# ScalarE seeds three PSUM banks in a fused convolution-and-diffusion kernel

## The chip, the cores and the metric

The kernel runs on one core of one Trainium2 chip. The metric is the device time of one execution in microseconds (us), as the median of several runs; lower is better. The changed kernel computes the same output as the kernel before.

## What is computed

The input x is 8 images of 128 rows, 128 columns and 256 channels, in float32. Layer 0 normalizes it in groups, and then works on every point:

```python
g  = relu(bn(dwconv3x3(h, wg)));  g1 = relu(bn(dwconv3x3(h, wg1)))
gy, gx = sobel(h)
Dx = 1/(gy*gy/4 + 1);  Dy = 1/(gx*gx/4 + 1)
ux = 0.5*(roll(g, 1, W) - roll(g, -1, W));  vy = 0.5*(roll(g1, 1, C) - roll(g1, -1, C))
Ax, Ay, Bx, By = g*DT, g1*DT, Dx*DT, Dy*DT;  E = (ux + vy)*DT
D  = 1/(1 + 2*Bx + 2*By)
for _ in range(5):
    prev = h
    h  = D*(c0*h0 - 2*E*h + cm_x*roll(h,1,W) + cp_x*roll(h,-1,W)
                          + cm_y*roll(h,1,C) + cp_y*roll(h,-1,C)) + D*2*DT*fsrc
    h0 = prev
x = x + relu(bn(h))
```

Layer 1 is a spectral convolution (a DFT along the channels, a Legendre transform along the rows of the image, a mixing of channels, and back), whose result is added to x.

## The kernel before

The program is a row of blocks, one after the other: statistics of x, a preparation of constants (`prep`), layer 0 (`layer0`), statistics again, then the three blocks of layer 1. The change touches `prep` for a few instructions and `layer0` for all the rest.

In `layer0` 128 partitions hold the image columns (W), and a unit is two image rows (`UR = 2`) by 256 channels, 512 float32 per partition. There are 512 units, and two of them, one pair, make a group of four rows that is loaded and stored at once. Each engine has its own program, written out by hand as one function `half(j, p)` per unit; p is j modulo 2 and chooses one of two buffers. A loop of 256 passes runs `half(2t+1, 1)` and `half(2t+2, 0)`. Within a half the engine works on several units: steps 1 to 3 of the iteration for unit j, steps 4 and 5 for unit j-1, the coefficients of unit j+1, and the convolution and the Sobel filter of unit j+2. Engines wait for each other by counting semaphores, and every engine runs its own list strictly in order.

What each engine does for one unit:

- TensorE: `turns` transposes blocks of input rows into the PSUM bank `turn`; `conv` opens the PSUM bank `cbank` with the batch-norm bias by one bf16 product (row_pick times conv_bias, 512 columns, L881) and adds 12 products of 32 output channels each; this is done for each half h of the channels. `sobel` is one product into `sbank`. `self_term` sums three products of 512 columns into `kbank`: part 0 (L904), part 1 (L906) and part 2 (L908, the identity matrix times b shifted by one channel). `shift_prev` and `shift_next` (L913, L918) move a coefficient by one partition through the same `kbank`. `accumulate(j, p, k)` adds all products of step k by transposing them onto `sum_bank` (L924), `turn_back` transposes the result back into `h_bank` (L961), and `turn_x` (L969) transposes the original rows into `turn`.
- VectorE: `products(j, p, k)` (L579) multiplies the coefficients by h (prod_c, prod_w, prod_self, and prod_old for steps 2 to 4), `denominator` makes pm, `coefficient` 1 to 8 make the coefficients (tnewton, rcp, xy, one_minus_d, minus_dab, co_self, co_src), `cross` makes co_cross. `last` (L579, x_tile) adds the rectified result out_turned and the `turn` bank into x1_tile. In the half with p = 0, `x1_statistics` (L683) follows it directly and reads both halves of x1_tile.
- ScalarE: it copies and rectifies what the others need: `block_rows` (L729), `f_copy` (L737), `convin_copy` (L754), `relu` (L761, out of cbank), `pads_ab` (L767, L768), `square` (L774), `reciprocal` (L786, L788), `shifted` (L800), `evacuate` (L804, sum_bank into h_turned), and `output` (L810, two instructions, sum_bank of step 5 into out_turned in SBUF).
- GpSimd (POOL): normalizes the next rows (`norm_scaled` makes s6 from x6, in the half with p = 1; then `norm_shifted`, `pair_sums`, `smoothed`, `differences`), and makes `old_sum` (prod_old plus co_src) and `start_term`. `norm_scaled` waits for pm_ready first, and then for x6_loaded, blocks_ready, f_ready and norm_step, since it overwrites the s6 from which ScalarE copies f.
- SyncE issues the loads of x and the store of x1_tile, which waits for x1_added.

The end of the ScalarE half, in the order of the program, is what the change rearranges most:

```python
shifted(j + 1, o, 0)
evacuate(j, p, 3)
shifted(j + 1, o, 1)
relu(j + 2, p, 1)
pads_ab(j + 2, p)
square(j + 2, p, 1)
block_rows(j + 3, o)      # next half begins: evacuate(j, p, 1); f_copy(j + 2, p)
```

The bank `turn` is used in turn by `turns(j+2, 0)`, `turns(j+2, 1)` and `turn_x(j-1)`.

Of the kernel before, what the change touches and what calls it, by code (L numbers as in the profile page):

```python
# [7 lines left out]
F32 = mybir.dt.float32  # L8
BF16 = mybir.dt.bfloat16
ALU = mybir.AluOpType  # L10
# [19 lines left out]
def shape_constants():  # L30
# [11 lines left out]
    for w in range(P):  # L42
# [11 lines left out]
        "ones": np.ones((P, P), np.float32),  # L54
        "row_pick": np.isin(i, (0, 32, 64)).astype(np.float32)[:, None] * np.ones((1, P), np.float32),
    }
# [35 lines left out]
def build(nc, x, wg, wg1, g_gamma, g_beta, g_mean, g_var, g1_gamma, g1_beta, g1_mean, g1_var,  # L92
# [13 lines left out]
    with ExitStack() as kernel_scope:  # L106
# [133 lines left out]
        with ExitStack() as scope:  # L240
            sb, ps, sem = alloc(scope)
            conv_w = sb("conv_w", [P, NB_, 3, 2, 2, CB])
            conv_bias = sb("conv_bias", [P, 2, 2, 2, HALF], BF16)
            row_pick = sb("row_pick", [P, P], BF16)
            norm_scale = sb("norm_scale", [P, B + 1, NLON])
# [5 lines left out]
            with ExitStack() as prep:  # L251
# [5 lines left out]
                tmp = sb2("bn_tmp", [P, 3, NLON])  # L257
                part = sb2("bias_part", [P, 3, 2, NLON], BF16)
                rest = sb2("bias_rest", [P, 2, NLON])
# [28 lines left out]
                def _(dve):  # L288
# [11 lines left out]
                    chain(nc.vector.memset(conv_w[:], 0.0))  # L300
                    chain(nc.vector.memset(conv_bias[:], 0.0))
                    chain(nc.vector.tensor_copy(row_pick[:], mat("row_pick")))
                    dve.wait_ge(loaded, 16 * LOADS)
# [29 lines left out]

                    chain(nc.vector.tensor_copy(part[:, 0], bn_bias[:, 0:2]))
                    chain(nc.vector.tensor_tensor(rest[:], bn_bias[:, 0:2], part[:, 0], ALU.subtract))
                    chain(nc.vector.tensor_copy(part[:, 1], rest[:]))
                    chain(nc.vector.tensor_tensor(rest[:], rest[:], part[:, 1], ALU.subtract))
                    chain(nc.vector.tensor_copy(part[:, 2], rest[:]))
                    for j in range(3):
                        q = slice(CB * j, CB * (j + 1))  # L340
                        for h in range(2):
                            for ro in range(2):
                                ins = nc.vector.tensor_copy(conv_bias[q, h, :, ro, :],
                                                            part[q, j, :, h * HALF:(h + 1) * HALF])
                        chain(ins)

# [61 lines left out]
            h_turned = [sb(f"h_turned{i}", turned_shape) for i in range(2)]  # L408
            out_turned = sb("out_turned", turned_shape)
            minus_04 = sb("minus_04", [P, 1])  # L410
# [11 lines left out]
                old_ready start_ready cross_done self_done shift_done shifted_ready f_ready f_scaled_ready  # L422
                x_turned x1_added x1_stats x1_stored padded mask_ready""".split()
            S = {k: sem(k) for k in names}
# [152 lines left out]
            def _(dve):  # L577
# [92 lines left out]

                def last(j, p):

                    if p == 0:
                        dve.wait_ge(S["x1_stored"], pair_of(j) * 16)
                    dve.wait_ge(out_ready[p], pair_of(j) * 2 + 2)
                    dve.wait_ge(S["x_turned"], j + 1)
                    tt(x1_tile[:, :, UR * p:UR * (p + 1)], out_turned[:], turn[:].rearrange("c (h r) w -> c h r w", h=2),
                       ALU.add, S["x1_added"])

                def x1_statistics(t):  # L680
# [6 lines left out]
                def half(j, p, previous=None):  # L687
# [37 lines left out]
            def _(act):  # L725
# [80 lines left out]
                def output(j, p):  # L806
                    act.wait_ge(accumulated[p], pair_of(j) * STEPS + STEPS)
                    act.wait_ge(S["x1_added"], j)
                    for h in range(2):
                        nc.scalar.activation(out_turned[:, h], sum_bank[p][:, h], ACT.Relu, scale=out_affine[:, 0, h:h + 1],  # L810
                                             bias=out_affine[:, 1, h:h + 1]).then_inc(out_ready[p], 1)

                def half(j, p, group, previous=True):

                    o = 1 - p
                    evacuate(j, p, 1)
                    f_copy(j + 2, p)
                    reciprocal(j + 1)
# [14 lines left out]
                    evacuate(j, p, 3)  # L833
                    shifted(j + 1, o, 1)
                    relu(j + 2, p, 1)
                    pads_ab(j + 2, p)
                    square(j + 2, p, 1)
                    block_rows(j + 3, o)

                nc.scalar.preload_act_table_set("natural_log_exp_and_others")  # L840
                for j in range(2):
                    block_rows(j, j)
                    mask_of(j, j, 0)
                    convin_copy(j, j, 0)
                    square(j, j, 0)
                    v_of(j, j)
                    convin_copy(j, j, 1)
                    square(j, j, 1)
                    relu(j, j, 0)
                    relu(j, j, 1)  # L850
                    pads_ab(j, j)
                    f_copy(j, j)
                    if j == 0:
                        f_scale(0, 0)
                        reciprocal(0)
                        old_coefficient(0, 0)
                        shifted(0, 0, 0)
                        shifted(0, 0, 1)
                block_rows(2, 0)
                half(0, 0, 1, previous=False)  # L860
                with act.Fori(0, NG) as t:
# [4 lines left out]
            def _(pe):  # L866
                def turns(j, h):
# [5 lines left out]
                    for g in range(4):  # L873
                        mm = nc.tensor.transpose(turn[:, g], blocks4[:, 4 * h + g].rearrange("p r c -> p (r c)"), mat("eye"))
# [21 lines left out]

                def self_term(j, q, parts=range(3)):

                    a, b = ab[:, 0, UR * q:UR * (q + 1)], ab[:, 1, UR * q:UR * (q + 1)]
                    if 0 in parts:  # L900
                        pe.wait_ge(S["pads_ab"], j * 2 + 2)
                        pe.wait_ge(S["relu_done"], j * 2 + 2)
                        pe.wait_ge(S["shifted_ready"], j * 2)
                        nc.tensor.matmul(kbank[:], mat("prev_minus_next"), a[:, :, inner], start=True, stop=False)  # L904
                    if 1 in parts:
                        nc.tensor.matmul(kbank[:], mat("minus_eye"), b[:, :, 2:NLON + 2], start=False, stop=False)  # L906
                    if 2 in parts:
                        nc.tensor.matmul(kbank[:], mat("eye"), b[:, :, 0:NLON], start=False, stop=True).then_inc(S["self_done"], 1)  # L908

# [54 lines left out]
                def turn_x(j, p):  # L964
                    pe.wait_ge(S["x2_loaded"], pair_of(j) * 16 + 16)
                    pe.wait_ge(S["convin_ready"], j * 2 + 8)
                    for h in range(2):
                        for r in range(UR):
                            mm = nc.tensor.transpose(turn[:, UR * h + r], x2[:, UR * p + r, h * HALF:(h + 1) * HALF], mat("eye"))  # L969
                    mm.then_inc(S["x_turned"], 1)  # L970

                def half(j, p, previous=True):
# [27 lines left out]
                    sobel(j + 2, p, 1)  # L1000

                for j in range(2):
                    turns(j, 0)
# [5 lines left out]
                    if j == 0:  # L1009
                        self_term(0, 0)  # L1010
                        shift_prev(0, 0)
# [336 lines left out]
```

## Time and profile before

| what | value |
|---|---|
| median of 3 runs | 19002.92 us (19001.92 to 19003.64) |
| the profiled execution, its own time | 19009.84 us |
| its span, first to last instruction | 19008.0 us |
| mean granted TensorE clock | 0.920 of full speed |
| PE busy | 17786.7 us, 94% of the span |
| DVE busy | 15228.4 us, 80% |
| ACT busy | 7711.3 us, 41% |
| POOL busy | 6747.1 us, 35% |

Busy is the time in which an engine has an instruction under way. An instruction can begin before the one ahead of it has ended, so the sum of durations can be larger than the busy time, and the distance between two starts is what an instruction costs its engine. A share over the whole span mixes blocks with different limits; `layer0` alone runs from about 0.6 ms to about 15.3 ms of the span. In the rows PE is the TensorE matmul queue, PEld its weight loads, DVE VectorE, ACT ScalarE, POOL GpSimd. Buffer numbers are left out of names (h_turned is h_turned0 or h_turned1, x_tile is x1_tile, s is s6, q is q2).

### The profile page before, as it was taken

The numbers are of one execution on the slowest core, as the hardware profiler recorded it, in microseconds if no ns is written. First come the engines' busy times: TensorE is split into PE (matmuls) and PEld (weight loads), VectorE is DVE, ScalarE is ACT, GpSimd is POOL, SyncE is SP. The second block draws the span as 40 slices with busy tenths as digits, with TensorE's granted clock in tenths as the row PEclk, the third lists the DMA queues.
The fourth block names the chain that finished last, engine by engine and source line by source line (L and its number), as shares of the span: only waits on it lengthen the run. The fifth ranks groups of instructions, "written<-read, shape, count | busy, mean of one in ns | idle before, by whom it ended". The sixth has DMA issues, their size and how long they took to land. (4 is left out here: it accounts for less than half of the span.)

```text
span 19008.0 us, 370546 instructions
## 1 busy us (share of the span) xinstructions
PE 17786.7 (94%) x124807; PEld 15303.5 (81%) x125834; DVE 15228.4 (80%) x20080; ACT 7711.3 (41%) x14158; POOL 6747.1 (35%) x3601
## 2 busy tenths in 40 slices
PE   6799999999999999999999999999999988877788
PEld 5688888888888888888888888888888878877766
DVE  7899999999999999999999999999999931100033
ACT  0344444444444444444444444444444432200033
POOL 0344444444444444444444444444444410000011
PEclk9899999999999999999999999999999965555589
DMA  8000000000000001000000000000000023344367
GB/s 291 29 31 31 33 33 31 32 34 31 31 32 34 31 31 35 31 31 32 34 31 31 32 34 31 32 34 31 31 32 34 31 82 96 97 117 112 114 249 275
DMA packets 894534, 1149.54 MB, mean 60 GB/s; under 512 B 38000, under 2 KB 762992, under 8 KB 894192
## 3 DMA queue, kind: packets, MB, share of 16 engines
q1 hardware_dynamic: 857648, 1015.01, 16.4%
q0 software_dynamic: 36864, 134.23, 1.7%
q8 instruction: 14, 0.23, 0.0%
q14 instruction: 8, 0.07, 0.0%
HBM read 880.66 MB, written 268.44 MB: 60 GB/s over the span
## 5 line engine op out<-in xcount | busy, mean ns | idle before, releaser
L493 POOL TENSOR_TENSOR prod_old<-prod_old,co_src 128x512 f32<-128x512 f32 x1537 | 2173.0, 1414 | 3598.3 <-DVE minus_dab L582 2303.6
L886 PE MATMUL cbank<-conv_w,convin 128*128 128x128 f32 x24720 | 3093.7, 275 | 53.9
L886 PEld LDWEIGHTS cbank<-conv_w,convin 128*128 128x128 f32 x24720 | 3003.4, 192 | 38.7 <-issue 0.7
L924 PE MATMUL sum_bank<-mats,prod_c 128*128 128x128 f32 x20504 | 2686.6, 274 | 119.2 <-DVE prod_c L579 119.2
L924 PE MATMUL sum_bank<-mats,prod_w 128*128 128x128 f32 x20504 | 2686.3, 274 | 17.2
L579 DVE TENSOR_TENSOR prod_c<-co_cross,h_bank 128x1020 f32<-128x1020 f32 (+1 forms) x4100 | 2625.8, 681 | 0.0
L804 ACT COPY h_turned<-sum_bank 128x512 f32<-128x512 f32 x2051 | 1200.8, 585 | 3351.4 <-PE sum_bank L924 3351.4
L924 PEld LDWEIGHTS sum_bank<-mats,prod_c 128*128 128x128 f32 x20504 | 2296.6, 141 | 240.3 <-DVE prod_c L579 240.1
L579 DVE TENSOR_TENSOR prod_w<-co_cross,h_bank 128x1024 f32<-128x1024 f32 x2050 | 2483.3, 1211 | 0.0
L924 PEld LDWEIGHTS sum_bank<-mats,prod_w 128*128 128x128 f32 x20504 | 2295.4, 141 | 137.9 <-DVE prod_w L579 137.9
L493 POOL TENSOR_TENSOR s<-x,norm_scale 128x1536 f32<-128x1536 f32 x258 | 889.9, 3449 | 2442.1 <-ACT f L737 1883.9
L961 PEld LDWEIGHTS h_bank<-mats,h_turned 128*128 128x128 f32 x8204 | 971.2, 142 | 871.1 <-ACT h_turned L804 451.8
L924 PE MATMUL sum_bank<-mats,prod_self 128*128 128x128 f32 x10252 | 1538.6, 273 | 0.0
L1235 POOL DMA_DIRECT2D y<-sy_out x256 | 192.8, 753 | 3476.7 <-DVE sy_out L1329 3457.8
L579 DVE TENSOR_TENSOR prod_self<-co_self,h_bank 128x512 f32<-128x512 f32 x2050 | 1390.5, 678 | 0.0
L579 DVE TENSOR_TENSOR prod_old<-co_old,h_bank 128x512 f32<-128x512 f32 x1538 | 1047.6, 681 | 255.0 <-PE sum_bank L924 255.0
L961 PE MATMUL h_bank<-mats,h_turned 128*128 128x128 f32 x8204 | 1248.4, 275 | 0.0
L579 DVE TENSOR_TENSOR co_cross<-xy,minus_dab 128x1024 f32<-128x1024 f32 x1028 | 1211.6, 1220 | 0.0
L924 PEld LDWEIGHTS sum_bank<-mats,prod_self 128*128 128x128 f32 x10252 | 1200.9, 141 | 0.0
L493 POOL TENSOR_TENSOR s<-s,norm_bias 128x1536 f32<-128x1536 f32 x258 | 893.5, 3463 | 858.4 <-DVE co_cross L579 858.3
L1175 PE MATMUL obank<-spec,wl 128*128 x4096 | 890.9, 377 | 325.4 <-DMA wl<-in_L_conv_weights 311.2
L1175 PEld LDWEIGHTS obank<-spec,wl 128*128 128x128 f32 x4096 | 889.3, 310 | 327.1 <-issue 327.1
(153 smaller groups left out, 30794.7 us busy)
## 6 DMA issues: line engine op xcount, KB each, us to landing
x<-in_x SPq DMA_DIRECT2D x515, 512.0 KB, 4.2
stat_rows<-in_x SPq DMA_DIRECT2D x256, 512.0 KB, 4.9
x_scratch<-x_tile SPq DMA_DIRECT2D x256, 512.0 KB, 2.6
an_rows<-x_scratch SPq DMA_DIRECT2D x256, 512.0 KB, 3.8
wl<-in_L_conv_weights SPq DMA_DIRECT2D x16, 8192.0 KB, 55.7
sy_rows<-x_scratch SPq DMA_DIRECT2D x256, 512.0 KB, 6.1
y<-sy_out POOLq DMA_DIRECT2D x256, 512.0 KB, 6.8
x<-in_x SPq DMA_DIRECT2D x518, 128.0 KB, 3.7
```

The source lines that it names most:

```text
L493: nc.gpsimd.tensor_tensor(out, a, b, op).then_inc(done, 1)
L579: nc.vector.tensor_tensor(out, a, b, op).then_inc(done, 1)
L804: nc.scalar.copy(h_turned[p][:], sum_bank[p][:]).then_inc(evacuated[p], 1)
L886: mm = nc.tensor.matmul(cbank[:, :, :, g4 * CB:(g4 + 1) * CB], convin[:, g, dx:dx + P], conv_w[:, g, dx], start=False, stop=(g4 == NB_ // ...
L924: mm = nc.tensor.matmul(bank[:, h, r], tile[:, r, h * HALF:(h + 1) * HALF], mat(through), is_transpose=True, start=(start and h == 0 and r ...
L961: mm = nc.tensor.transpose(h_bank[p][:, r, h * HALF:(h + 1) * HALF], h_turned[p][:, h, r], mat("eye"))
L1175: mm = nc.tensor.matmul(obank[l][c][:, m].rearrange("p s b -> p (s b)"), wl[i][:, :, l, 2 * m + c], part, start=True, stop=True)
L1235: pool.dma_start(y_rows[:, bass.ds((t * NR + i) * RG, RG), :], out[i][:]).then_inc(stored[i], 16)
```

## The change

1. The bias of the convolution is no longer a TensorE product. ScalarE copies conv_bias (now float32, on all partitions) into `cbank` (`bias_seed`), right after the `relu` that empties the bank, and all conv products add onto it. The preparation that split the bias into three bf16 parts, and the matrix row_pick, are gone.
2. Part 2 of `self_term` is no longer a TensorE product: ScalarE copies that slice of ab into `kbank` (`self_seed`), after `pads_ab`, and the products of parts 0 and 1 add onto it. The very first unit keeps its three products.
3. `output` writes the rectified result into `turn` (PSUM) in place of out_turned (SBUF), and `turn_x` adds the transposed x onto it, so `turn_x` now waits for `output`. The sum is then copied by ScalarE from `turn` to x1_tile (`x1_copy`), behind the second `shifted` and ahead of the second `relu`. VectorE's `last` is gone; `x1_statistics` stays on VectorE, and waits for the ScalarE copy.
4. `f_copy` stands ahead of `evacuate(j, p, 1)` instead of behind it. `block_rows` stays on ScalarE where it was.

The core of the diff:

```diff
+                def bias_seed(j, h):
+
+                    act.wait_ge(S["cbank_open"], 1)
+                    act.wait_ge(S["relu_done"], j * 2 + h)
+                    nc.scalar.copy(cbank[:], conv_bias[:, h]).then_inc(S["bias_set"], 1)
+
+                def self_seed(j, q):
+
+                    act.wait_ge(S["pads_ab"], j * 2 + 2)
+                    act.wait_ge(S["shifted_ready"], j * 2)
+                    nc.scalar.copy(kbank[:], ab[:, 1, UR * q:UR * (q + 1), 0:NLON]).then_inc(S["self_seeded"], 1)
+
+                def x1_copy(j, p):
+                    if p == 0:
+                        act.wait_ge(S["x1_stored"], pair_of(j) * 16)
+                        act.wait_ge(S["x1_stats"], pair_of(j) * 2)
+                    act.wait_ge(S["x_turned"], j + 1)
+                    nc.scalar.copy(x1_tile[:, :, UR * p:UR * (p + 1)], turn[:].rearrange("c (h r) w -> c h r w", h=2)).then_inc(S["x1_added"], 1)
...
                 def output(j, p):
                     act.wait_ge(accumulated[p], pair_of(j) * STEPS + STEPS)
-                    act.wait_ge(S["x1_added"], j)
+                    act.wait_ge(S["convin_ready"], j * 2 + 8)
                     for h in range(2):
-                        nc.scalar.activation(out_turned[:, h], sum_bank[p][:, h], ACT.Relu, scale=out_affine[:, 0, h:h + 1],
+                        nc.scalar.activation(turn[:, UR * h:UR * (h + 1)], sum_bank[p][:, h], ACT.Relu, scale=out_affine[:, 0, h:h + 1],
                                              bias=out_affine[:, 1, h:h + 1]).then_inc(out_ready[p], 1)
...
                     o = 1 - p
+                    f_copy(j + 2, p)
                     evacuate(j, p, 1)
-                    f_copy(j + 2, p)
...
                     relu(j + 2, p, 0)
+                    bias_seed(j + 2, 1)
                     if previous:
                         output(j - 1, o)
...
                     shifted(j + 1, o, 1)
+                    if previous:
+                        x1_copy(j - 1, o)
                     relu(j + 2, p, 1)
+                    bias_seed(j + 3, 0)
                     pads_ab(j + 2, p)
+                    self_seed(j + 2, p)
                     square(j + 2, p, 1)
                     block_rows(j + 3, o)
...
                         pe.wait_ge(S["convin_ready"], j * 2 + h + 1)
-                        pe.wait_ge(S["relu_done"], j * 2 + h)
-                        nc.tensor.matmul(cbank[:].rearrange("p k r c -> p (k r c)"), row_pick[:],
-                                         conv_bias[:, h].rearrange("p k r c -> p (k r c)"), start=True, stop=False, skip_group_check=True)
+                        pe.wait_ge(S["bias_set"], j * 2 + h + 1)
...
                     pe.wait_ge(S["x2_loaded"], pair_of(j) * 16 + 16)
-                    pe.wait_ge(S["convin_ready"], j * 2 + 8)
+                    pe.wait_ge(out_ready[p], pair_of(j) * 2 + 2)
...
-                    self_term(j + 1, o, (1, 2))
+                    self_term(j + 1, o, (1,))
...
                     coefficient(j + 1, o, 8)
                     if previous is not None:
-                        last(j - 1, o)
                         if o == 1:
                             x1_statistics(previous)
```

What this does to the order of instructions is seen at two places. The first is the end of VectorE's half with p = 0. Before:

```order
L582 SCALAR_TENSOR_TENSOR co_src<-one_minus_d,f_scaled 128x512 [waits old_summed1]
L579 TENSOR_TENSOR x_tile<-out_turned,turn 128x2x256 [waits x_turned,out_ready1]
L683 ISA [waits x1_added]
L683 BN_STATS stats<-x_tile 128x6
L683 ISA
L683 BN_STATS stats<-x_tile 128x6
```

And in the changed kernel:

```order
L568 SCALAR_TENSOR_TENSOR co_src<-one_minus_d,f_scaled 128x512 [waits old_summed1]
L660 ISA [waits x1_added]
L660 BN_STATS stats<-x_tile 128x6
L660 ISA
L660 BN_STATS stats<-x_tile 128x6
```

The addition has left VectorE, and x1_added, for which the statistics wait, is now given by ScalarE.

The second place is the end of a ScalarE half with the start of the next (co_cross<-kbank is `shifted`, ab<-cbank is `relu`, q<-sbank is `square`, blocks<-s is `block_rows`). Before:

```order
L800 COPY co_cross<-kbank 128x512 [waits shift_done]
L761 ACTIVATE ab<-cbank 128x2x2x128 [waits coef_step,conv_done]
L767 COPY ab<-ab 128x2 [waits relu_done]
L768 COPY ab<-ab 128x2
L774 ACTIVATE q<-sbank 128x512 [waits coef_step,sobel_done]
L727 ISA
L728 REGISTER_ALU [waits norm_step]
L729 COPY blocks<-s 128x1024 [waits turned]
L803 ISA
L804 COPY h_turned<-sum_bank 128x512 [waits accumulated0]
L734 ISA
L737 COPY f<-s 128x512 [waits norm_step,start_ready,products_done0]
```

And in the changed kernel:

```order
L750 COPY x_tile<-turn 128x2x256 [waits x_turned,x1_stats]
L756 ACTIVATE ab<-cbank 128x2x2x128 [waits coef_step,conv_done]
L736 REGISTER_ALU [waits cbank_open]
L737 COPY cbank<-conv_bias 128x512 [waits relu_done]
L762 COPY ab<-ab 128x2 [waits relu_done]
L763 COPY ab<-ab 128x2
L743 COPY kbank<-ab 128x512 [waits shifted_ready,pads_ab]
L769 ACTIVATE q<-sbank 128x512 [waits coef_step,sobel_done]
L703 ISA
L705 COPY blocks<-s 128x1024 [waits turned,norm_step]
L710 ISA
L713 COPY f<-s 128x512 [waits norm_step,start_ready,products_done0]
```

Three full-size copies (x_tile, cbank, kbank) now stand ahead of the last `square`, and f is copied before the first sum is evacuated.

## Rows read from the trace of the kernel before

**Rows 1.** Windows: stretch, its length, busy by engine, TensorE clock, DMA share, GB/s.

```profile
8000.95:8028.29 27.34, 26.71 (x205) 23.04 (x206) 26.41 (x37) 12.42 (x23) 11.86 (x6) 1.00 0.15 48
8028.29:8058.37 30.08, 29.98 (x219) 25.24 (x220) 29.32 (x39) 14.54 (x27) 13.59 (x7) 1.00 0.04 17
```

**Rows 2.** Timeline, VectorE: start, duration, and the wait in brackets.

```profile
8000.95 1.28 DVE L579 TENSOR_TENSOR prod_c<-co_cross,h_bank 128x1020 f32<-128x1020 f32 x2
...
8008.86 1.22 DVE L579 TENSOR_TENSOR prod_w<-co_cross,h_bank 128x1024 f32<-128x1024 f32 x1
...
8028.29 1.28 DVE L579 TENSOR_TENSOR prod_c<-co_cross,h_bank 128x1020 f32<-128x1020 f32 x2
...
8036.38 1.21 DVE L579 TENSOR_TENSOR prod_w<-co_cross,h_bank 128x1024 f32<-128x1024 f32 x1
...
8045.23 0.68 DVE L579 TENSOR_TENSOR x_tile<-out_turned,turn 128x512 f32<-128x512 f32 x1
...
8046.05 1.29 DVE L683 BATCH_NORM_STATS2 stats<-x_tile 128x512 f32 x2
...
8050.29 0.69 DVE L582 SCALAR_TENSOR_TENSOR pm<-q,v 128x512 f32<-128x512 f32 x1
...
8058.37 1.28 DVE L579 TENSOR_TENSOR prod_c<-co_cross,h_bank 128x1020 f32<-128x1020 f32 x2
```

**Rows 3.** Timeline, TensorE: around the two kinds of product that go.

```profile
8004.35 0.60 PE L924 MATMUL sum_bank<-mats,prod_self 128*128 128x128 f32 x4
8005.00 1.50 PE L886 MATMUL cbank<-conv_w,convin 128*128 128x128 f32 x12
...
8029.19 1.02 PE L908 MATMUL kbank<-ab,mats 128*128 128x512 f32 x2
8030.05 0.60 PE L961 MATMUL h_bank<-mats,h_turned 128*128 128x128 f32 x4
8030.49 0.60 PE L874 MATMUL turn<-mats,blocks 128*128 128x128 f32 x4
```

**Rows 4.** Timeline, all engines: from the fifth sum to pm, first stretch.

```profile
8011.69 1.02 ACT L810 ACTIVATE out_turned<-sum_bank,out_affine 128x256 f32<-128x256 f32 x2 [2.78 <-PE sum_bank L924]
...
8012.35 0.60 PE L969 MATMUL turn<-mats,x 128*128 128x128 f32 x4
...
8017.82 1.02 PE L918 MATMUL kbank<-co_cross,mats 128*128 128x512 f32 x2
...
8018.89 0.58 ACT L800 COPY co_cross<-kbank 128x512 f32<-128x512 f32 x1 [0.28 <-PE kbank L918]
...
8020.70 0.60 ACT L761 ACTIVATE ab<-cbank 128x512 f32<-128x512 f32 x1 [1.23 <-PE cbank L886]
...
8022.19 0.69 DVE L582 SCALAR_TENSOR_TENSOR pm<-q,v 128x512 f32<-128x512 f32 x1 [0.25 <-ACT q L774]
```

**Rows 5.** Timeline: VectorE's waits ahead of prod_old, one per stretch.

```profile
8026.35 0.69 DVE L579 TENSOR_TENSOR prod_old<-co_old,h_bank 128x512 f32<-128x512 f32 x1 [0.55 <-PE sum_bank L924]
...
8054.35 0.69 DVE L579 TENSOR_TENSOR prod_old<-co_old,h_bank 128x512 f32<-128x512 f32 x1 [0.45 <-PE sum_bank L924]
```

**Rows 6.** Timeline: ScalarE, GpSimd and VectorE around GpSimd's sums, both stretches.

```profile
8023.04 2.92 POOL L493 TENSOR_TENSOR row_pair<-s 128x1280 f32<-128x1280 f32 x1 [4.00 <-DVE pm L582]
...
8024.18 0.59 ACT L804 COPY h_turned<-sum_bank 128x512 f32<-128x512 f32 x1 [1.08 <-PE sum_bank L924]
...
8024.66 0.62 ACT L737 COPY f<-s 128x512 f32<-128x512 f32 x1
...
8052.66 0.62 ACT L737 COPY f<-s 128x512 f32<-128x512 f32 x1
8053.18 0.72 ACT L786 ACTIVATE rcp<-pm,minus 128x512 f32<-128x512 f32 x1
...
8053.73 3.45 POOL L493 TENSOR_TENSOR s<-x,norm_scale 128x1536 f32<-128x1536 f32 x1 [7.29 <-ACT f L737]
...
8054.96 2.77 DVE L582 SCALAR_TENSOR_TENSOR tnewton<-pm,rcp 128x512 f32<-128x512 f32 x1
```

More of the change, by code:

```diff
@@ L8 @@
 F32 = mybir.dt.float32
-BF16 = mybir.dt.bfloat16
 ALU = mybir.AluOpType
@@ L332, in _ @@
                         chain(ins)
[L334 to L345, printed above, removed]
+                    for h in range(2):
+                        for ro in range(2):
+                            ins = nc.vector.tensor_copy(conv_bias[:, h, :, ro, :], bn_bias[:, 0:2, h * HALF:(h + 1) * HALF])
+                    chain(ins)
                     for b in range(B + 1):
@@ L858, in _ @@
                         shifted(0, 0, 1)
+                    else:
+                        self_seed(1, 1)
                 block_rows(2, 0)
+                bias_seed(2, 0)
                 half(0, 0, 1, previous=False)
@@ L873, in turns @@
                     for g in range(4):
-                        mm = nc.tensor.transpose(turn[:, g], blocks4[:, 4 * h + g].rearrange("p r c -> p (r c)"), mat("eye"))
+                        mm = nc.tensor.matmul(turn[:, g], blocks4[:, 4 * h + g].rearrange("p r c -> p (r c)"), mat("eye"),
+                                              is_transpose=True, start=(g == 0), stop=True, skip_group_check=True)
                     mm.then_inc(S["turned"], 1)
@@ L895, in sobel, with self_term @@
                                      start=True, stop=True).then_inc(S["sobel_done"], 1)
-                def self_term(j, q, parts=range(3)):
+                def self_term(j, q, parts=range(3), seeded=True):
                     a, b = ab[:, 0, UR * q:UR * (q + 1)], ab[:, 1, UR * q:UR * (q + 1)]
@@ L902, in self_term @@
                         pe.wait_ge(S["relu_done"], j * 2 + 2)
-                        pe.wait_ge(S["shifted_ready"], j * 2)
-                        nc.tensor.matmul(kbank[:], mat("prev_minus_next"), a[:, :, inner], start=True, stop=False)
+                        if seeded:
+                            pe.wait_ge(S["self_seeded"], j)
+                        nc.tensor.matmul(kbank[:], mat("prev_minus_next"), a[:, :, inner], start=not seeded, stop=False, skip_group_check=True)
                     if 1 in parts:
-                        nc.tensor.matmul(kbank[:], mat("minus_eye"), b[:, :, 2:NLON + 2], start=False, stop=False)
-                    if 2 in parts:
-                        nc.tensor.matmul(kbank[:], mat("eye"), b[:, :, 0:NLON], start=False, stop=True).then_inc(S["self_done"], 1)
+                        mm = nc.tensor.matmul(kbank[:], mat("minus_eye"), b[:, :, 2:NLON + 2], start=False, stop=seeded, skip_group_check=True)
+                        if not seeded:
+                            mm = nc.tensor.matmul(kbank[:], mat("eye"), b[:, :, 0:NLON], start=False, stop=True, skip_group_check=True)
+                        mm.then_inc(S["self_done"], 1)
                 def shift_prev(j, p):
@@ L965, in turn_x @@
                     pe.wait_ge(S["x2_loaded"], pair_of(j) * 16 + 16)
-                    pe.wait_ge(S["convin_ready"], j * 2 + 8)
+                    pe.wait_ge(out_ready[p], pair_of(j) * 2 + 2)
                     for h in range(2):
                         for r in range(UR):
-                            mm = nc.tensor.transpose(turn[:, UR * h + r], x2[:, UR * p + r, h * HALF:(h + 1) * HALF], mat("eye"))
+                            mm = nc.tensor.matmul(turn[:, UR * h + r], x2[:, UR * p + r, h * HALF:(h + 1) * HALF], mat("eye"),
+                                                  is_transpose=True, start=False, stop=True, skip_group_check=True)
                     mm.then_inc(S["x_turned"], 1)
@@ L1000, in half @@
                     sobel(j + 2, p, 1)
+                nc.tensor.matmul(cbank[:].rearrange("p k r c -> p (k r c)"), mat("eye"), conv_bias[:, 0].rearrange("p k r c -> p (k r c)"),
+                                 start=True, stop=True).then_inc(S["cbank_open"], 1)
                 for j in range(2):
@@ L1009, in _ @@
                     if j == 0:
-                        self_term(0, 0)
+                        self_term(0, 0, seeded=False)
                         shift_prev(0, 0)
```

20 lines of the change are left out of this document (5 added, 15 removed).

## The prediction

> **What bounds the kernel now.** I read the windows first. In the middle of `layer0` the trace repeats every two units. I cut one pass of the loop at the moments when VectorE starts products(j, p, 2): stretch A lasts 27.34 us and stretch B 30.08, together 57.42 [rows 1, 2]; 256 passes are 14,700 us of the 19,008. The reader is to see two things. TensorE is busy 26.71 and 29.98 us, VectorE 26.41 and 29.32: TensorE is the bound, and VectorE is 1.8% behind it, so work taken from TensorE alone is worth little beyond that. And VectorE's own time is not all work: in B its tnewton takes 2.77 us, while pm, of the same form, takes 0.69, because GpSimd's norm_scaled is running; tnewton ends at 8057.73, 0.55 after GpSimd's 8057.18 [rows 2, 6]. VectorE also waits 0.25 ahead of pm for ScalarE's square, and 0.55 and 0.45 ahead of prod_old for TensorE [rows 4, 5]. ScalarE is busy 26.96 of 57.42 us: it has room, but only as an average. So I lay the changed order along the timeline, from anchor to anchor, and ask which wait ends last.
>
> **What goes.** TensorE: part 2 of self_term costs 0.86 (start to start); four transposes cost 0.44, so in the 0.65 from prod_self to conv the bias product takes 0.21 [rows 3]. Per pass that is 2 x 0.86 + 4 x 0.21 = 2.56 us. VectorE: x_tile, start to start 0.82 in B with the handover to the statistics; in A I take its duration less the usual overlap, 0.60 [rows 2]. With 54.1 us of TensorE work left per pass TensorE no longer bounds. Its weight loads for these products go too, and no DMA is added or moved.
>
> **What comes.** Per unit ScalarE gets two bias copies, one self copy and one x1 copy. Two independent copies start 0.48 apart (evacuate and f) [rows 6], one ends 0.59 after its start: some 4 us per pass, 31 of 57, no bound. What counts is who stands behind them.
>
> **Stretch A** (time from 8000.95). The fifth step's prod_w ends at 9.13; `output` starts 1.61 later, at 10.74, and takes 1.02 [rows 2, 4]. Here the change adds a wait: turn_x used to start at 11.40, now it needs the result, 11.76 and 0.08 of handover (between the 0.05 from shift_next to its copy and the 0.16 from pm to row_pair [rows 4, 6]), so 11.84. Behind it TensorE is unbroken up to the second relu, 8.35 us in the trace [rows 4], less one bias product: relu starts at 19.98. From relu to pm it was 1.49 us; now the bias copy (0.48), the self copy (0.48) and about 0.1 for the pads, on which the self copy waits, stand between: pm at 22.53. Before it was at 21.24. VectorE, without x_tile, would be there by 20.4, so it waits for `square` some two microseconds: a longer wait takes the place of the one of 0.25. From pm to the end of A it was 6.10 us; the 0.55 ahead of prod_old goes, since TensorE is then ahead by more than pm is late. Late next are block_rows (about 1.1 later, ends near 23.4, where `turns` asks for it: 0.2 on TensorE, which has slack) and the evacuation behind f, covered by `turns` and self_term part 0 on TensorE, 1.3 us.
>
> The unknown is what a ScalarE write into PSUM costs; no row shows one. The nearest row: with one operand in PSUM a copy takes 0.59, with none 0.62 [rows 6]. I take the same 0.04 off for the last output, the bias copy and the self copy, 0.12 in all. Ends: 0.10 less for each, down to the start distance, and 0.13 more, as the dearest copy-sized instruction of these rows, 0.72. So **A = 22.53 - 0.12 + 6.10 - 0.55 = 27.96**, 0.62 longer.
>
> The Trainium skill (ScalarE: Activation LUTs, "Step-by-step: what each stage is for") says that PSUM is the lower-latency destination for ScalarE; the trace agrees for a read only, by that 0.04. If writes gained 0.10 each by that rule, the sum would be 0.4 less per pass than what I take.
>
> **Stretch B** (time from 8028.29). prod_w ends at 9.30, output runs from 10.91 to 11.89 (with the 0.04), turn_x starts at 11.97. From turn_x to the second `shifted` copy it is 6.54 us [rows 4], less 0.21: 18.30. x1_copy is queued behind it: 18.78, ends 19.37. VectorE comes to the statistics at 16.94, where x_tile now starts, and must wait for it: they start at 19.42, before at 17.76 [rows 2]. So freeing VectorE of 0.82 makes this point 1.66 later. pm follows 4.24 later, as before, at 23.66 (square is ready by 22.7) and ends at 24.35. Now GpSimd: norm_scaled started 0.45 after f ended, at 25.44 [rows 6]; f is now copied ahead of the evacuation and is no longer the last. It waits for pm_ready, behind which it takes seven sequencer and engine steps. row_pair took two and 0.16, norm_scaled from f five and 0.45: about 0.6. It starts at 24.95, ends at 28.40, tnewton ends 0.55 later at 28.95, and the stretch 0.64 after that: **B = 29.59**, 0.49 shorter. The gain is all from the early end of norm_scaled. The other end is no hold at all: tnewton would start 8.91 - 0.45 after the statistics, at 27.88, and B would be 29.21.
>
> **Sum.** 27.96 + 29.59 = 57.55, against 57.42: +0.13 x 256 = +33 us. The preparation loses a dozen short VectorE instructions once, some microseconds, which I set to nothing: that is below what can be told apart. The profiled execution took 19,009.8 us, so 19,043; the median is 6.9 us lower, and the forecast is **19,036 us**. A measurement of this kernel can tell a change from none beyond about 0.2%, 38 us: the forecast is no change.
>
> **Rivals.**
> - *Faster, by GpSimd's earlier release* (0.28). Norm_scaled starts soon after f, VectorE is not held, B = 29.21, and PSUM writes are 0.05 cheaper each (four in A, two in B): 27.76 + 29.11 = 56.87, -0.55 x 256 = -141 us, 18,862. For it: VectorE's free path and the held one are only 0.38 apart. Against: the steps after pm. It needs 0.3 us per pass to show.
> - *Slower, by ScalarE's writes into PSUM* (0.33). All that sits between the fifth sum and pm, or the statistics, is on the path: six such instructions per pass. At 0.72 us, 0.13 more than now, the pass takes 58.33, +0.91, so 19,236. It decides early: from 0.01 each the time passes +0.2%. The same place takes any further delay of `square` or x1_copy. For it: nothing hides them; against: reads of PSUM are no dearer than reads of SBUF.
> - *TensorE stays the bound and all its saving shows* (0.03). Then the pass is 56.69 - 2.56 = 54.13 us and the time 18,161. Against it: VectorE waits for x1_copy, as the order of instructions says.
> - *The clock falls* (0.02). TensorE gets short idle gaps in front of turn_x and of VectorE's products, about 3 us of 57; the granted clock is 1.00, 2.4 GHz, in both stretches [rows 1]. At 1.2 GHz its 54.1 us would be 108, and the time 32,000. Against: in A it is idle 0.63 of 27.34 us now and keeps 1.00. The Trainium skill (TensorE: Matmul & The Clock Gate, "Part 4: PE-mode transpose") says that transposes do not count as busy to the clock in the same way, and the change removes only products, none of the transposes; no row here shows a fall in this block.
>
> **Numbers.** The forecast's own case has 0.34. Faster by over 0.2%: the first rival, the third, and nothing else, 0.31. Slower by over 0.2%: the second and the clock, 0.35. Within: 0.34. The likeliest case's own range is 18,965 to 19,041. The range for 8 in 10 takes in the first rival and most of the second: 18,850 to 19,200; outside lie the extremes of the second, the third and the fourth.
>
> **What the profile will show.** The statistics wait for ScalarE's x_tile about 2.5 us once per pass, from about 19.4 in B. VectorE's pm waits for `square` about 2 us in A and not in B. The waits ahead of prod_old are gone. tnewton in B takes about 1.1 us, no more 2.77. TensorE is busy near 94% with short waits ahead of turn_x (for out), prod_c and prod_w. ScalarE copies into cbank and kbank take 0.55 us. The forecast is wrong if these take 0.7 or 0.5, if norm_scaled starts right after f, or if pm in A is not the place where VectorE waits.

## The result, and the profile after

The changed kernel takes 19,150.9 us, median of 4 runs (19,147.6 to 19,165.3), against 19,003.3 for the kernel before: a ratio of 1.0078, 95% interval 1.0061 to 1.0096. It is slower by 148 us, a little less than 0.8%. The forecast was no change, 19,036, with a range of 18,850 to 19,200: the range holds the time, but the central value is 115 us short, and "no change" was not what came: the interval lies wholly above 1.

One pass of the loop is cut at the same anchors as before [rows 1]. The windows of the changed kernel (length, busy time by engine, granted clock, DMA share, GB/s):

```profile
8010.46:8038.61 28.15, 26.99 (x207) 22.96 (x207) 26.31 (x35) 15.19 (x29) 11.85 (x6) 1.00 0.14 47
8038.61:8068.46 29.85, 28.52 (x212) 23.46 (x210) 27.08 (x37) 16.23 (x30) 13.61 (x7) 1.00 0.04 18
```

A pass takes 58.00 us, before 57.42; 0.58 x 256 = 148 us, all of the difference. Stretch A is 0.81 longer, stretch B 0.23 shorter. VectorE is busy 53.39 of 58.00 us (26.31 and 27.08) and TensorE has given up its 2.56 us of work, so neither is full any more; the clock is 1.00 as before. Where the time stands is in VectorE's waits, taken from 6 ms of the trace (us in total, times, longest):

```profile
DVE stats L660 <- ACT x_tile L750: 271.3, 103, 2.6
DVE pm L568 <- ACT q L769: 177.5, 104, 1.7
```

Before, the first of these was not there, the second was 0.25 once per pass [rows 4], and prod_old waited for TensorE twice per pass [rows 5], which is gone. VectorE traded waits for TensorE against longer waits for ScalarE.

Stretch A in the timeline, from the fifth sum to pm, answers to [rows 4]:

```profile
8018.36 1.21 DVE L565 TENSOR_TENSOR prod_w<-co_cross,h_bank 128x1024 f32<-128x1024 f32 x1
...
8021.28 0.99 ACT L805 ACTIVATE turn<-sum_bank,out_affine 128x256 f32<-128x256 f32 x2 [2.40 <-PE sum_bank L930]
...
8022.33 0.66 PE L975 MATMUL turn<-mats,x 128*128 128x128 f32 x4 [0.31 <-ACT turn L805]
...
8026.82 1.72 POOL L479 TENSOR_TENSOR prod_old<-prod_old,co_src 128x512 f32<-128x512 f32 x1
...
8027.33 2.36 DVE L565 TENSOR_TENSOR prod_c<-co_cross,f 128x1020 f32<-128x1020 f32 x2
...
8030.51 0.60 ACT L756 ACTIVATE ab<-cbank 128x512 f32<-128x512 f32 x1 [0.74 <-PE cbank L890]
8031.15 0.59 ACT L737 COPY cbank<-conv_bias 128x512 f32<-128x512 f32 x1
...
8031.67 0.19 ACT L762 COPY ab<-ab 128x2 f32<-128x2 f32 x1
...
8031.99 0.59 ACT L743 COPY kbank<-ab 128x512 f32<-128x512 f32 x1
...
8032.51 0.59 ACT L769 ACTIVATE q<-sbank 128x512 f32<-128x512 f32 x1
...
8033.00 1.04 ACT L705 COPY blocks<-s 128x1024 f32<-128x1024 f32 x1
8033.14 0.69 DVE L568 SCALAR_TENSOR_TENSOR pm<-q,v 128x512 f32<-128x512 f32 x1 [1.71 <-ACT q L769]
...
8034.28 0.63 PE L879 MATMUL turn<-mats,blocks 128*128 128x128 f32 x4 [0.32 <-ACT blocks L705]
```

The reader is to follow the queue: turn_x stands behind the output; then, behind relu, the copy into cbank, the pads and the copy into kbank push square and block_rows back, and both VectorE (1.71) and TensorE (0.32) wait for their results. x1_copy stands in that queue too, but relu behind it waits 0.74 for TensorE anyway. Nor did taking x_tile off VectorE help in this stretch: prod_c from f now begins in its place, beside GpSimd's sum, and takes 2.36 us; before, behind x_tile, it took 1.76 (at 8018.44). Stretch B, around the statistics and norm_scaled, answers to [rows 2, 6]:

```profile
8057.54 0.59 ACT L750 COPY x_tile<-turn 128x512 f32<-128x512 f32 x1
8058.28 1.29 DVE L660 BATCH_NORM_STATS2 stats<-x_tile 128x512 f32 x2 [2.63 <-ACT x_tile L750]
...
8061.28 1.22 DVE L565 TENSOR_TENSOR prod_w<-co_cross,f 128x1024 f32<-128x1024 f32 x1
...
8062.41 0.69 DVE L568 SCALAR_TENSOR_TENSOR pm<-q,v 128x512 f32<-128x512 f32 x1
...
8062.74 0.62 ACT L713 COPY f<-s 128x512 f32<-128x512 f32 x1 [0.34 <-DVE prod_w L565]
...
8063.80 3.47 POOL L479 TENSOR_TENSOR s<-x,norm_scale 128x1536 f32<-128x1536 f32 x1 [7.03 <-ACT f L713]
...
8066.54 1.28 DVE L568 SCALAR_TENSOR_TENSOR tnewton<-pm,rcp 128x512 f32<-128x512 f32 x1
```

The statistics wait 2.63 us. norm_scaled starts 0.44 after the end of f, and f itself had waited 0.34 for VectorE's prod_w. tnewton takes 1.28, not 2.77 as before: the gain from the early f is there, and it is less than what the two waits take.

### The profile page after: what moved, and what is told of

It is laid out like the page before. It is cut to its first block and busy times, and to the rows that moved or that the text cites. A ratio compares the mean times of both kernels' runs of the same rounds, so it can differ in the third digit from the quotient of the medians.

```text
span 19146.5 us, 370540 instructions
## 1 busy us (share of the span) xinstructions
PE 17487.0 (91%) x123780; PEld 14820.3 (77%) x123780; DVE 14625.0 (76%) x19553; ACT 8861.3 (46%) x16215; POOL 6748.2 (35%) x3601
## 5 line engine op out<-in xcount | busy, mean ns | idle before, releaser
L890 PEld LDWEIGHTS cbank<-conv_w,convin 128*128 128x128 f32 x24720 | 2922.2, 192 | 8.9 <-issue 8.9
L967 PEld LDWEIGHTS h_bank<-mats,h_turned 128*128 128x128 f32 x8204 | 926.9, 141 | 930.5 <-ACT h_turned L799 780.6
L479 POOL TENSOR_TENSOR row_pair<-s 128x1280 f32<-128x1280 f32 x258 | 755.7, 2929 | 1395.1 <-DVE pm L568 1394.9
```

What stands on the lines that cost most here:

```text
L479: nc.gpsimd.tensor_tensor(out, a, b, op).then_inc(done, 1)
L890: mm = nc.tensor.matmul(cbank[:, :, :, g4 * CB:(g4 + 1) * CB], convin[:, g, dx:dx + P], conv_w[:, g, dx], start=False, stop=(g4 == NB_ // ...
L967: mm = nc.tensor.transpose(h_bank[p][:, r, h * HALF:(h + 1) * HALF], h_turned[p][:, h, r], mat("eye"))
```

## The experiments

Times are medians; the kernel before stood at 18,997 to 19,001 us beside them. Theory 1 was mine: the order of ScalarE's queue sets the pass, through these waits.

**Square alone ahead.** In the changed kernel:

```diff
                     bias_seed(j + 3, 0)
+                    square(j + 2, p, 1)
                     pads_ab(j + 2, p)
                     self_seed(j + 2, p)
-                    square(j + 2, p, 1)
                     block_rows(j + 3, o)
```

> In the changed kernel one pass of the loop takes 58.00 us, stretch A (from products(j, p, 2) of the half with p = 0 backwards, 28.15) plus stretch B (29.85). This kernel only moves the last square ahead of pads_ab and self_seed. Theory 1 (the order of ScalarE's copies sets pm in stretch A): square starts about 0.84 us sooner, right behind the bias copy; VectorE's wait ahead of pm in A falls from 1.71 to about 0.9 us, A becomes about 27.3, B stays near 29.85 because there GpSimd's norm_scaled sets the end; 0.84 x 256 = 215 us less than the changed kernel, about 18,936. Theory 2 (turn_x waiting for output, so TensorE, sets the pass, and VectorE's waits only mirror it): no change, 19,151.

Measured 19,150.2 (ratio to before 1.0080, 1.0063 to 1.0096): no change against the changed kernel, as theory 2 said. But the waits had moved. VectorE in stretch A of this kernel:

```profile
8036.68 0.69 DVE L568 SCALAR_TENSOR_TENSOR pm<-q,v 128x512 f32<-128x512 f32 x1 [0.86 <-ACT q L769]
...
8041.08 0.69 DVE L565 TENSOR_TENSOR prod_old<-co_old,h_bank 128x512 f32<-128x512 f32 x1 [0.78 <-PE sum_bank L930]
```

pm came 0.85 sooner, and then prod_old waited 0.78 for TensorE. block_rows ended where it had, and behind it stand turns, the self product, turn_back and the fourth sum. (Counted from the second relu, it ends at 3.54 here and at 3.53 in the changed kernel, and prod_old starts at 6.18 and at 6.17.) So theory 1 as first put was wrong: two chains leave ScalarE's queue and end within 0.1 us of each other. The next edit tests that.

**Square and block_rows ahead.** As above, with block_rows moved too:

```diff
                     bias_seed(j + 3, 0)
+                    square(j + 2, p, 1)
+                    block_rows(j + 3, o)
                     pads_ab(j + 2, p)
                     self_seed(j + 2, p)
-                    square(j + 2, p, 1)
-                    block_rows(j + 3, o)
```

> The run with square alone moved ahead showed no change: pm came 0.85 us sooner in stretch A, but VectorE then waited 0.78 ahead of prod_old, because block_rows ended where it had, and TensorE's turns, the first self_term product, turn_back and the fourth sum stand behind it. This kernel moves both square and block_rows ahead of pads_ab and self_seed, else it is the changed kernel. Theory 1, mended (stretch A has two chains out of ScalarE's queue, square to pm and block_rows to prod_old, tied within 0.1 us): block_rows ends 0.85 sooner, turns is then ready when TensorE is, 0.48 sooner, A falls from 28.15 to about 27.7, B stays 29.85; about 19,033. Theory 2 (TensorE sets the pass): no change, 19,151.

Measured 19,032.2 (1.0018, 1.0008 to 1.0028), 119 us less than the changed kernel, as the mended theory said, and theory 2 falls. What is left of the waits:

```profile
DVE stats L660 <- ACT x_tile L750: 273.7, 104, 2.6
DVE pm L568 <- ACT q L769: 89.7, 104, 0.9
DVE prod_old L565 <- PE sum_bank L930: 32.4, 104, 0.3
```

**Statistics later.** In the changed kernel, on VectorE:

```diff
                     products(j, p, 1)
+                    if late is not None:
+                        x1_statistics(late)
                     denominator(j + 1, o)
...
-                    if previous is not None:
-                        if o == 1:
-                            x1_statistics(previous)
```

x1_copy of the next group waits for these later statistics.

> The changed kernel with the statistics of a group moved into the next VectorE half, behind products(j, p, 1) and ahead of pm. Theory 1: the wait of 2.6 us for x1_copy goes; products start at 17.0 of stretch B instead of 20.9, but pm is then set by square (about 22.9 instead of 23.8) and norm_scaled by the order of ScalarE's copies (start about 24.7 instead of 25.2), so B is only about 0.5 shorter and A is as it was: 123 us less, about 19,028. If the wait for x1_copy were the whole loss, it would be 2.6 x 256 = 670 us less, about 18,480. Theory 2: no change, 19,151.

Measured 19,039.7 (1.0020, 1.0011 to 1.0030). The wait of 2.63 us is gone altogether, and 111 us come of it, 0.43 per pass, not 670. The other 2.20 us stand elsewhere in stretch B:

```profile
8005.43 2.37 DVE L565 TENSOR_TENSOR prod_c<-co_cross,f 128x1020 f32<-128x1020 f32 x2
...
8011.46 0.69 DVE L568 SCALAR_TENSOR_TENSOR pm<-q,v 128x512 f32<-128x512 f32 x1 [0.73 <-ACT q L771]
...
8015.60 1.66 DVE L568 SCALAR_TENSOR_TENSOR tnewton<-pm,rcp 128x512 f32<-128x512 f32 x1
```

prod_c now runs beside GpSimd's sum and takes 2.37 instead of 1.28 (1.09), pm waits 0.73 for square, and tnewton takes 1.66 instead of 1.28 (0.38). A wait's length is not its price.

**f back behind evacuate.** In the changed kernel the two lines change places.

> The changed kernel with f_copy back behind evacuate(j, p, 1), one part of the change undone. Theory 1 (the end of stretch B is set by f, then norm_scaled, then tnewton): f starts 1.4 us later in B, norm_scaled too, tnewton is held that much longer, B becomes about 31.3 and the time about 19,151 + 1.4 x 256 = 19,515. A rival: VectorE's own path is nearly as long as the hold, so that little is seen in the first half microsecond, and the loss is 0.9 us per pass or less, about 19,380. If f's place does nothing: 19,151.

Measured 19,510.7 (1.0267, 1.0250 to 1.0284), 360 us more. norm_scaled starts 1.06 after the start of f in this order too, and tnewton takes 2.70 us, 1.42 more, which is the 1.41 per pass that the kernel loses. The hold by norm_scaled is on the path to its full length.

**f alone.** The kernel before, with nothing but

```diff
+                    f_copy(j + 2, p)
                     evacuate(j, p, 1)
-                    f_copy(j + 2, p)
```

> The kernel before with one part of the change alone: f_copy ahead of evacuate. Theory 1: f starts 1.7 us sooner in stretch B, norm_scaled ends that much sooner, and tnewton is held 2.1 us less 1.7; TensorE then loses the waits of 1.3 us that it had in A: a pass of 56.2 to 56.7 us in place of 57.42, 18,690 to 18,820. If f's place is worth nothing without the other parts: 19,003.

Measured 18,634.9 (0.9810, 0.9793 to 0.9826). This one line, alone, makes the kernel faster by 1.9%, more than I had said. Its VectorE and GpSimd rows around the hold:

```profile
8038.48 3.46 POOL L493 TENSOR_TENSOR s<-x,norm_scale 128x1536 f32<-128x1536 f32 x1 [5.60 <-ACT f L737]
8041.39 1.11 DVE L582 SCALAR_TENSOR_TENSOR tnewton<-pm,rcp 128x512 f32<-128x512 f32 x1
```

Its pass is 56.0 us, and in 6 ms of its trace no wait of TensorE for another engine is listed: here TensorE is the bound. It fits the kernel before, where TensorE waited some 1.4 of the 57.42 us for prod_c and prod_w, counted from start to start.

**The x1 part alone on top of f.** f first, output into PSUM, turn_x behind it, x1_copy on ScalarE; both seeds left out (the same lines as in the diff of the change).

> The run with only f moved (18,635), with the third part of the change alone on top: output into PSUM, turn_x behind it, x1_copy on ScalarE, and no seeds. Theory 1: turn_x comes 0.45 us later in each half on a TensorE that has no slack, and the statistics wait for x1_copy until 19.9 of stretch B; a pass of about 57.4 us, about 18,990, so this part alone costs some 350 us, and the two seeds the rest, some 160. Rival (the seeds are the larger loss, and the x1 part only matters with them): within 100 us of 18,635.

Measured 19,249.5 (1.0131, 1.0114 to 1.0148), 615 us more than with f alone, and more than theory 1 gave. Against the run with f alone stretch A is 0.28 longer (27.86 against 27.58) and stretch B 2.11 (30.53 against 28.42): nearly all of the loss is where the statistics stand. They wait 3.0 us, not 2.6; TensorE, which here has the products that the seeds would take, comes to shift_next 0.68 later than in the changed kernel (18.07 against 17.39 of B):

```profile
DVE stats L673 <- ACT x_tile L751: 306.2, 103, 3.0
DVE pm L581 <- ACT q L770: 81.2, 103, 0.8
DVE prod_old L578 <- PE sum_bank L923: 80.9, 205, 0.5
```

No run separates the two halves of this part, the late turn_x and x1_copy's place in the queue.

**The seeds without the x1 part.** The changed kernel with out_turned, `last` and the early turn_x restored.

> The changed kernel with the third part undone: output writes SBUF, turn_x does not wait for it, VectorE adds the two (last), and the statistics follow it; both seeds and the early f stay. Theory 1: turn_x is 0.47 us earlier, so pm in A is 0.47 earlier (A about 27.7), and in B the statistics start at 17.8 instead of 19.7, pm at about 22.1, norm_scaled near 24.3, so B is about 29.0: a pass of 56.6 us, about 18,800, faster than both kernels. Theory 3 (the two seeds on ScalarE are the loss): it stays slower than the kernel before, above 19,050.

Measured 18,775.3 (0.9879, 0.9863 to 0.9896), near the 18,800 of theory 1. Theory 3 falls as put, but it held a part: with f alone it is 18,634.9, so the seeds at their places cost 140 us. Set on top of f and the seeds, the x1 part costs 19,150.9 - 18,775.3 = 376 us.

**The seeds, one by one, and their places.** Five kernels with `last` on VectorE and f early. First, both seeds, with square, block_rows and f ahead of the self copy:

```diff
                     bias_seed(j + 3, 0)
-                    pads_ab(j + 2, p)
-                    self_seed(j + 2, p)
                     square(j + 2, p, 1)
                     block_rows(j + 3, o)
...
                     f_copy(j + 2, p)
+                    pads_ab(j + 1, o)
+                    self_seed(j + 1, o)
                     evacuate(j, p, 1)
```

> VectorE's last restored (as in the run with the sum on VectorE, 18,775, a pass of 56.52 us), both seeds kept, and ScalarE's order at the end of a half now relu, bias copy, square, block_rows, f_copy, and only then pads_ab and self_seed. Theory 1: A 0.5 shorter (block_rows no longer holds turns), B 0.86 shorter (f, and so norm_scaled and the end of tnewton, come that much sooner): a pass of 55.2 us, about 18,430. TensorE's own work is 54.1 us per pass, so if its remaining waits for VectorE's products cannot shrink it stops near 55.7, about 18,560. Should the order of ScalarE not matter: 18,775.

Measured 18,554.7 (0.9766, 0.9750 to 0.9782): not 18,430, and near the 18,560 that I had named, but by another wait than the one for VectorE's products. The self copy now comes late for TensorE in both stretches:

```profile
8022.12 1.10 PE L917 MATMUL kbank<-ab,mats 128*128 128x512 f32 x2 [0.28 <-ACT kbank L754]
...
8024.13 0.69 DVE L566 TENSOR_TENSOR prod_old<-co_old,h_bank 128x512 f32<-128x512 f32 x1 [0.77 <-PE sum_bank L938]
```

Second, the same with the self product back on TensorE and no self copy (`seeded=False` for all units):

> The previous kernel but one (sum on VectorE, best order of ScalarE), with part 2 of self_term back on TensorE and no self copy; the bias copies stay. It tells what the self seed is worth once nothing waits for it. TensorE has 1.72 us more per pass, 55.9 in all, so a pass of about 56.3 us, about 18,720, some 250 more than with the seed. If TensorE is still not the bound there, both are the same.

Measured 18,481.8 (0.9727, 0.9711 to 0.9743): faster without the seed, where I expected slower. At that place the seed cost 73 us, although it takes 1.72 us per pass from TensorE. My 55.9 us of TensorE work was too much: it comes from busy time, and an instruction lasts longer than the distance to the next start (0.27 us for the last transpose of a group against 0.11), so busy time covers part of each short wait. From start to start it is 56.0 less the 0.84 of the bias products, 55.2, and the measured pass is 55.4. Third, no seeds at all, in the same order:

> The kernel before with f_copy ahead of evacuate, and pads_ab moved behind square, block_rows and f_copy; no seeds at all. It tells what the bias seed is worth against the run with the self product on TensorE (18,482). TensorE has 55.96 us of work per pass; the run with only f moved stands at 56.0 us (18,635) with VectorE waiting for TensorE, so theory 1 (TensorE is the bound here) says no change from that: 18,635. If ScalarE's order were the bound: less than 18,600.

Measured 18,636.0 (0.9807, 0.9790 to 0.9823), as f alone. So with TensorE as the bound ScalarE's order is worth nothing, and the bias seed alone is worth 18,636.0 - 18,481.8 = 154 us of the 215 that its 0.84 us per pass would give. Fourth, both seeds again, with the bias copy moved to where ScalarE is idle and the self copy back ahead of block_rows; against the first of these kernels:

```diff
                     relu(j + 2, p, 1)
-                    bias_seed(j + 3, 0)
+                    pads_ab(j + 2, p)
                     square(j + 2, p, 1)
+                    self_seed(j + 2, p)
                     block_rows(j + 3, o)
...
                     f_copy(j + 2, p)
-                    pads_ab(j + 1, o)
-                    self_seed(j + 1, o)
                     evacuate(j, p, 1)
...
                     convin_copy(j + 2, p, 0)
+                    bias_seed(j + 2, 0)
```

> Sum on VectorE, both seeds kept, and now each seed where ScalarE has time: relu, pads, square, self copy, block_rows, then f_copy and evacuate, and the bias copy of the next unit's first half only behind convin_copy, where ScalarE was idle and cbank is not asked for until conv. TensorE has 54.1 us of work per pass, VectorE some 55 with what is left of the hold by norm_scaled. Theory 1: no wait for a seed is left, VectorE bounds, a pass of 54.9 to 55.1 us, about 18,380, the fastest so far. If the seeds cost what they save wherever they stand: no better than 18,482, the run with the self product on TensorE.

Measured 18,481.8 (0.9725, 0.9709 to 0.9742): not the 18,380 of theory 1; tnewton took 1.59 us. The last run moves the self copy behind f_copy in this order:

> The run with the bias copy moved later (18,482) ended at the same time as the run with the self product on TensorE: there tnewton in stretch B still took 1.59 us, 0.9 of it the hold by norm_scaled, which starts behind f. Here the self copy goes behind f_copy too, so block_rows and f end 0.48 us sooner and norm_scaled with them. Theory 1 (VectorE bounds and the rest of the hold is on the path): tnewton 1.1 us, a pass 0.48 us shorter, about 18,360, the fastest of all. If the self copy behind f holds the first self_term product, as it did in the earlier order with the bias copy ahead, or if the hold is not on the path: 18,480.

Measured 18,403.3 (0.9687, 0.9670 to 0.9705), the fastest of all and 3.9% faster than the changed kernel. Its rows:

```profile
8022.37 0.62 ACT L724 COPY f<-s 128x512 f32<-128x512 f32 x1
...
8023.43 3.48 POOL L480 TENSOR_TENSOR s<-x,norm_scale 128x1536 f32<-128x1536 f32 x1 [5.14 <-ACT f L724]
...
8026.24 1.22 DVE L569 SCALAR_TENSOR_TENSOR tnewton<-pm,rcp 128x512 f32<-128x512 f32 x1
```

The pass lost 0.31 us, not 0.48. block_rows does come 0.52 sooner behind square, but f starts 1.16 after it, where in the run before it was 0.94: it starts 0.24 after the end of VectorE's prod_w, as in the changed kernel, so prod_w holds it here too. With both seeds placed so, they are worth 18,634.9 - 18,403.3 = 232 us.

Set one on top of the other, the parts of the change are: f alone -362 us, the x1 part +615, the two seeds -99, in all +154. The sum is bound to come out, as it is a chain of differences that ends at the changed kernel (+148 beside its own runs of the kernel before). What it shows is that the prices are not the parts' own: in the other order the seeds cost 140 and the x1 part 376.

## Why the prediction missed, step by step

- *The pass.* Forecast 57.55 us, measured 58.00; 0.45 x 256 = 115 us, the whole miss. VectorE's busy time was 1.7% behind TensorE's (55.73 against 56.69 us), not 1.8. The forecast of no change rested on +0.13 per pass, the balance of two terms of over half a microsecond, and 0.15 was all that parted it from "slower". That step failed: the balance was known less well than that. The range held the time, but with some luck: its upper end was set by the rival with dear PSUM writes, and these did not come.
- *Stretch A.* Forecast 27.96, measured 28.15. The wait for the output and the late turn_x (11.84 forecast, 11.87 measured) are as told. The wait ahead of pm is where it was put, but 1.71 and not about 2: VectorE is there at 20.97, not at 20.4, since the 0.60 of x_tile went to prod_c, which GpSimd's sum now holds longer. pm was at 22.68, not 22.41: 0.07 came from the stretch up to relu, and the rest from the price of the copies. I took 0.12 off for writing PSUM and counted 0.48 from start to start; the rows show 0.52 for both seeds. These terms were mis-sized by 0.20 in all. From pm to the end it was 5.47, forecast 5.55.
- *A chain that I costed at nothing.* I wrote that block_rows, 1.1 later, would hold turns by 0.2 on a TensorE with slack. By my own sum it is 1.3 (pm goes from 21.24 to 22.53); it started 1.44 later (22.54 against 21.10). The hold was 0.32, and the run with square alone ahead and the run with both ahead show that this chain ended as late as the one through pm: square alone was worth nothing, both together 119 us.
- *Stretch B.* Forecast 29.59, measured 29.85. The statistics started at 19.67, not 19.42: 0.15 of it was there at shifted (18.45 against 18.30), and the handover to the statistics took 0.15, not the 0.05 that I had put there. pm was at 23.80, not 23.66. The wait for x1_copy was 2.63, forecast 2.5.
- *What starts norm_scaled.* Here a step failed by its mechanism. I let it start 0.6 after pm, by its steps behind pm_ready, at 24.95. It started 0.44 after f, at 25.19, and f was held by prod_w, its reader in the old buffer: a wait of f_copy that stood in the code and that I left out. Of the 0.24 that norm_scaled came late, 0.14 is pm's lateness and 0.10 is this step. Its start right behind f is one of the signs that I had named of a wrong forecast.
- *tnewton* took 1.28, forecast about 1.1; the run with f back shows 2.70 and 360 us. *The waits ahead of prod_old* went, as told.
- *The rivals.* The slower one named the right place (what sits between the fifth sum and pm, or the statistics) but with the wrong price: writes into PSUM were not dear. TensorE as the bound did not come, and is what one finds with f moved alone. The faster one had VectorE not held at all; tnewton took 1.28, so it was held, only less. The clock stayed at 1.00 in both stretches.
- *PSUM writes.* By the profile's groups over 6 ms the copies into cbank and into kbank take 0.591 us each on average, the copy out of PSUM 0.586, the copy f with no operand in PSUM 0.621:

```profile
L799 ACT COPY h_turned<-sum_bank 128x512 f32<-128x512 f32 x827 | 484.3, 586 | 1212.0 <-PE sum_bank L930 1212.0
...
L737 ACT COPY cbank<-conv_bias 128x512 f32<-128x512 f32 x413 | 244.1, 591 | 24.4
...
L713 ACT COPY f<-s 128x512 f32<-128x512 f32 x207 | 128.5, 621 | 35.5 <-DVE prod_w L565 35.5
...
L743 ACT COPY kbank<-ab 128x512 f32<-128x512 f32 x207 | 122.2, 591 | 6.6
```

  The Trainium skill (ScalarE: Activation LUTs, "Step-by-step: what each stage is for") says that PSUM is ScalarE's lower-latency destination. The trace agrees, with 0.03 us per instruction. I had forecast 0.55 for the copies into cbank and kbank: I took the gain from 0.59 in place of 0.62, so I counted it twice.

## What to carry to other kernels

Removing work from the bounding engine pays only as far as the second engine's waits allow, and here the relieving copies stood in front of the two results that the others were waiting for: in these runs the seed copies paid (232 us) where nobody waited behind them, the bias copy where ScalarE was idle and the self copy behind f, and cost 140 us right behind the instruction that empties the bank. A change of several parts should be priced part by part: one line (f ahead of evacuate) was worth 362 us, and another part hid it. The price of a part also depends on what else is in: it is a price in one kernel, not of the part. And where two chains leave one queue and end together, moving one of them shows nothing; read what the next wait is before calling an instruction harmless.

## What the runs showed of the hardware

In these traces a VectorE instruction with both inputs in SBUF that begins while a two-input GpSimd instruction is under way does not end before it, and one with an input in PSUM is not held. tnewton (0.69 us alone) took 2.77, 2.70, 1.59, 1.28, 1.22 and 1.11 us, each time ending about 0.55 after norm_scaled. prod_c from f took 2.36 in place of 1.28 beside GpSimd's sum into prod_old, while x_tile, which reads the bank `turn`, took its 0.68 in the same place. It also goes the other way, and what began first goes on. From the run with only f moved:

```profile
8031.06 0.68 DVE L582 SCALAR_TENSOR_TENSOR co_src<-one_minus_d,f_scaled 128x512 f32<-128x512 f32 x1
8031.22 1.65 POOL L493 TENSOR_TENSOR prod_old<-prod_old,co_src 128x512 f32<-128x512 f32 x1 [1.07 <-DVE prod_old L579]
```

Here co_src, begun first, takes its 0.68, and GpSimd's sum takes 1.65 in place of 1.28. The Trainium skill (GPSIMD Engine Reference, "1. Specifications") says that the SBUF interfaces are shared with VectorE, with contention for instructions with two SBUF inputs. The trace agrees, by these durations. That a copy on a third engine, 1.7 us earlier, was worth 1.9% through this hold is what I had not expected in its size.
